# The expert tiles of a mixture-of-experts stage in two lists, the first of sixteen tiles of three batches

## The edit

The tables of a first list of 16 tiles are made in two slots of the last batch from the ranks of batches 0 to 2; it has full tiles alone, sorted by expert. Tile 0's rows are gathered and turned before the last output product. The sixteen tiles run as soon as their experts are split, and the routing of the last batch is cut in pieces that stand behind the steps of tiles 1 to 14 on each engine. The other 23 tiles form a second list, again sorted over all eight experts. The normalised rows of the last batch are made in place in `acc`; their turned copy and the logits go through `y[:, 1]` and `ps_out`, so tiles 0 to 7 have the single buffer `y[:, 0]`. Three units of the low split move to GpSimd.

```diff
+    EARLY = 16
+    LATE = TILES - EARLY
...
+            12: [(("norm", 0), [("early_counts", 0)]), (("k", 0), [("early_sizes", 0)]), (("q", 0), [("early_map", 0)]),
+                 (("pv", 6), [("early_slots", 0)]), (("v", 3), [("early_read", 0)])],
+            13: [(("k", 0), [("early_experts", 0)])]}
...
+            N - 1: [(("pv", 2), [("early_copy", 0)]), (("pv", 4), [("w_high", 0), ("w_low", 0)]),
+                    (("ot", 0), [("w_high", 1), ("w_low", 1)])],
+            N: [(("pv", 0), [("first_gathers", 0), ("w_high", 2), ("w_low", 2)]), (("pv", 3), [("w_high", 3), ("w_low", 3)]),
+                (("pv", 5), [("w_high", 4), ("w_low", 4)]), (("pv", 7), [("w_high", 5)])],
+            N + 1: [(("o", 3), [("first_tile", 0)])]}
...
+            def gather_hook(j):
+                if j == 9:
+                    make_counts(B - 1)
+                if j == EARLY:
+                    pool.wait_ge(slots_ready, 2)
+                    pool.wait_ge(last_h_stored, 16)
+                    pool.wait_ge(gains_stored, 16 * B)
+                if j == EARLY + 3:
+                    pool.wait_ge(experts_listed, 2)
...
+            def ahead_of_silu(j):
+                if 3 <= j < 3 + QT:
+                    turn_copy(j - 3)
+                if j == 9:
+                    second_exp(B - 1)
...
+            def behind(j):
...
+                if 1 <= j < 4:
+                    w_low(WEIGHT_UNITS - 4 + j)
...
+                if j == 7:
+                    convert(c)
...
+                    pick_first(c, logits[:])
+                elif j == 8:
+                    pick_second(c)
+                elif j == 9:
+                    gains(c)
+                elif j == 10:
+                    read_ranks(c)
+                    place(c)
+                elif j in (11, 12):
+                    for i in range(MARKS // 2):
+                        mark(c, (j - 11) * MARKS // 2 + i)
+                    if j == 12:
+                        map_tiles(d)
+                elif j == 13:
+                    fold(c)
+                elif j == 14:
+                    list_slots(d)
+                    list_experts(d)
...
+            def behind_products(j):
...
+                if 3 <= j < 3 + QT:
+                    logits_of(c, j - 3, y[:, 1], ps_out[:, 0:E])
+                if j in (12, 13):
+                    for i in range(MARKS // 2):
+                        add_mark(c, (j - 12) * MARKS // 2 + i)
...
+    SINGLE = 8
+
+    def y_of(j):
+
+        return 0 if j < SINGLE else j % 2
...
         def down_of(j, parity):
             act.wait_ge(y_done, j + 1)
-            if inside(j, 2, TILES):
-
-                act.wait_ge(y_added[parity], 16 * (j // 2))
-            nc.scalar.activation(y[:, parity], ps_y[parity], ACT.Copy).then_inc(y_ready, 1)
+            former = former_of(j)
+            if former is not None:
+                act.wait_ge(y_added[former % 2], 16 * (former // 2 + 1))
+            nc.scalar.activation(y[:, y_of(j)], ps_y[parity], ACT.Copy).then_inc(y_ready, 1)
```

More of the change, by code:

```diff
@@ L196, in desk @@
             view["whole"] = whole
-            marks = MARK_RING * P // 2
+            marks = (LAST_RING if last else MARK_RING) * P // 2
             sizes = dict(mark=QT * E, chosen=CHOICES * QT * E, picked=(QT + 1) * E, place_of=QT * E, marked=CHOICES * QT * E,
@@ L202, in desk @@
                 view.update(slices(consts[:, 2 * P + COUNTS:], minus_p=TILES, begins=E, lower=E * E))
-                sizes.update(of_experts=E, begin=1, tile_of=TILES, end=E, lowest=E * E, ended=TILES * E,
-                             expert=TILES, edge=TILES, slot_pad=TILES)
+                sizes.update(of_experts=E, begin=1, tile_of=TILES, end=E, expert=LATE, edge=LATE, slot_pad=TILES)
             view.update(slices(temps, **sizes))
+            if last:
+                view.update(slices(view["in_tile"], ended=LATE * E, lowest=E * E))
             view["sum_of"], view["picked_end"] = view["picked"][:, 0:QT * E], view["picked"][:, QT * E:]
@@ L217, in flamingo_block, with ring_of @@
         slot_desk = desk(xn_flat[:, 0:500], xn_flat[:, 1900:1900 + COUNTS].bitcast(I32), xn_flat[:, 500:1900], False)
-        last_desk = desk(last_counts[:], last_hT[:].rearrange("p t d -> p (t d)")[:, 0:COUNTS + TABLE_COUNTS].bitcast(I32), acc_flat, True)
+        last_desk = desk(acc_flat[:, 0:500], tile_rows[:, 4 * D - 300:4 * D - 300 + COUNTS + TABLE_COUNTS].bitcast(I32),
+                         acc_flat[:, 500:QT * D], True)
+        EARLY_COUNTS = EARLY + 2 * E + E * E
+        early = slices(xn_flat[:, 1320:1900], whole=EARLY_COUNTS, minus_p=EARLY, begins=E, reached=E, lower=E * E,
+                       full=E, products=E * E, end=E, first=E, begin=1, is_full=1, tile_of=EARLY, ended=EARLY * E,
+                       token=EARLY, sum=EARLY, expert=EARLY, edge=EARLY, pad=EARLY)
+        early["counts"] = xn_flat[:, 1320 + EARLY_COUNTS:1320 + 2 * EARLY_COUNTS]
+        early["masks"] = xn_flat[:, 1320 + EARLY_COUNTS + EARLY:1320 + 2 * EARLY_COUNTS]
+        early["found"] = early["token"]
+        def ring_of(c):
+            return LAST_RING if c == B - 1 else MARK_RING
         def desk_of(c):
@@ L477, in steps_of @@
             for table, wanted in ((PREPARATION, next_batch(n)), (ROUTING, routed_batch(n))):
-                if wanted is not None:
+                if wanted is not None and (table is PREPARATION or n % H < 12 or wanted == B - 2):
                     for before, added in table.get(n % H, []):
@@ L670, in _ @@
         def _(pool):
+            tile_programs = tiles["gpsimd"](pool, EARLY, T - SQ)
             nc.gpsimd.memset(ident[:], 0.0).then_inc(ident_zero, 1)
@@ L751, in _ @@
                 w_low(u)
[L752 to L755, removed]
+            tile_programs["gather"](2, 0)
+            first = UNITS_OF_POOL + UNITS_AMONG
+            for u in range(first, first + 3):
+                w_low(u)
+            pool.wait_ge(weights_low_pool, UNITS_OF_POOL + 3)
+            pool.wait_ge(experts_ready, EXPERTS_AMONG)
+            pool.sem_inc(experts_ready, 1)
+            def gather_hook(j):
[3 more added lines that the diff above has]
+                    pool.wait_ge(slots_ready, 2)
+                    pool.wait_ge(last_h_stored, 16)
+                    pool.wait_ge(gains_stored, 16 * B)
+                if j == EARLY + 3:
+                    pool.wait_ge(experts_listed, 2)
+            tile_programs["run"](gather_hook)
         @block.scalar
         def _(act):
+            tile_programs = tiles["scalar"](act)
             for one, source in ((gate, g_xattn), (ffn_gate, g_ffn)):
@@ L885, in _ @@
             nc.scalar.activation(spare, eps, ACT.Sqrt).then_inc(table_swapped, 1)
-            for u in range(6, 13):
+            for u in range(6, 12):
                 w_high(u)
+            act.wait_ge(out_done, QT * N)
+            tile_programs["hT_of"](0, 0)
             h_std(B - 1)
@@ L890, in _, with turn_copy, behind_silu @@
             nc.scalar.dma_start(x2_v[B - 1], acc[:]).then_inc(acc_moved, 16)
[L891 to L900, removed]
-                w_high(u)
[L902 to L905, removed]
+            nc.scalar.activation(spare, eps, ACT.Silu).then_inc(table_swapped, 1)
+            for u in range(12, 21):
+                w_high(u)
+            def turn_copy(t):
+                c = B - 1
+                act.wait_ge(hT_done, QT * c + t + 1)
+                if t:
+                    act.wait_ge(logits_done, QT * c + t)
+                high(y[:, 1], ps_out[:], hT_ready)
+            def ahead_of_silu(j):
[3 more added lines that the diff above has]
+                    second_exp(B - 1)
+            def behind_silu(j):
+                if j in (1, 2):
+                    for u in (range(21, 23) if j == 1 else range(23, WEIGHT_UNITS)):
+                        w_high(u)
+            act.wait_ge(hT_ready, QT * (B - 1))
+            tile_programs["run"](ahead_of_silu, behind_silu, lambda: act.wait_ge(logits_done, QT * B))
         @block.vector
         def _(dve):
+            tile_programs = tiles["vector"](dve)
             nc.vector.memset(eps[:], EPS).then_inc(consts_ready, 1)
@@ L1027, in fold, with early_sizes @@
                 nc.vector.tensor_tensor(token_of[:], token_of[:], route_banks(c)[1][:, 0:P], ALU.add).then_inc(folded, 1)
+            def early_sizes():
+                d = early
+                dve.wait_ge(early_made, 4)
+                step(nc.vector.tensor_copy(d["counts"], d["whole"].bitcast(I32)))
+                step(nc.vector.tensor_scalar(d["masks"], d["masks"], 0.0, None, ALU.is_ge))
+                step(nc.vector.tensor_scalar(d["full"], base[:], 1.0 / P, -0.5 * (P - 1) / P, ALU.mult, ALU.add))
+                step(nc.vector.tensor_scalar(d["full"], d["full"], ROUND, None, ALU.add))
+                step(nc.vector.tensor_scalar(d["full"], d["full"], -ROUND, None, ALU.add))
```

(168 more changed lines are left out.)

162 lines of the change are left out of this document (85 added, 77 removed).

## The program it belongs to

```python
x = x + jnp.tanh(g_xattn[0]) * _L0_xattn_ref(_layernorm(x, axis=-1), ctx_2048, Wq, Wk, Wv, Wo)   # per batch
x = x + jnp.tanh(g_ffn[0]) * _L0_ffn_ref(_layernorm(x, axis=-1), router_gate, expert_gate_up, expert_down)

# _L0_ffn_ref, hidden_states [2048, 512]
logits = hs @ router_gate.T                       # [2048, 8]
topk_scores, topk_idx = top_k(softmax(logits), 2) # scores normalised to a sum of 1
order = argsort(ids_f); token_slots = order % T   # pairs sorted by expert
for e in range(8):                                # rows of expert e alone
    inter = inter + where(m, x, 0) @ expert_gate_up[e]      # [512, 2*256]
h = up * silu(gate)                               # even and odd columns
for e in range(8):
    out_rows = out_rows + where(m, h, 0) @ expert_down[e]   # [256, 512]
out = zeros.at[token_slots].add(out_rows * scores_sorted[:, None])
```

## Where the time went without the edit

| | |
|---|---|
| median of 3 runs | 2117.41 us (2114.99 to 2118.32) |
| the profiled execution | 2115.07 us, its span 2113.1 us |
| mean granted TensorE clock | 0.988 |
| busy: TensorE | 2042.2 us (97%) |
| busy: VectorE | 1484.5 us (70%) |
| busy: ScalarE | 1097.6 us (52%) |
| busy: GpSimd | 810.1 us (38%) |
| first product of the first tile | 1903.14 us from the span's start |
| last copy to `y` | 2107.53 us |

### Profiler output for the unedited kernel

How to read it: one execution, slowest core, us unless ns; L and a number is a source line. 1 busy time by engine, 2 the same in 40 slices (tenths; PEclk the granted TensorE clock), 3 DMA queues, 4 the chain that set the end, 5 groups by cost and what they waited for, 6 DMA issues and landing times.

```text
span 2113.1 us, 29496 instructions
## 1 busy us (share of the span) xinstructions
PE 2042.2 (97%) x10502; PEld 1717.9 (81%) x10502; DVE 1484.5 (70%) x2202; ACT 1097.6 (52%) x1975; POOL 810.1 (38%) x560
## 2 busy tenths in 40 slices
PE   7999999999999999999999999999999999859998
PEld 6888888888888888888888888888888888747776
DVE  5777667777777778776777787776677686683332
ACT  4555555565555555555655554655555545553333
POOL 1333333363333333443333333443333333344544
PEclk9999999999999999999999999999999999969999
DMA  4656544545666544547555445545454544644554
GB/s 135 150 128 146 130 120 103 127 107 151 147 149 146 135 110 103 127 115 183 118 144 143 121 109 132 124 108 147 109 129 118 135 101 102 184 173 81 101 95 73
DMA packets 247855, 267.25 MB, mean 126 GB/s; under 512 B 101080, under 2 KB 183000, under 8 KB 247712
## 3 DMA queue, kind: packets, MB, share of 16 engines
q1 hardware_dynamic: 236816, 241.35, 46.3%
q0 software_dynamic: 9552, 21.93, 5.3%
q10 hardware_dynamic: 1344, 2.10, 0.3%
HBM read 113.16 MB, written 21.82 MB: 64 GB/s over the span
## 4 chain that ended last, share of the span: by engine, by line
PE 85%; DVE 6%; DMA 4%; issue 2%; ACT 1%; SPq 1%; POOL 0%; POOLq 0%; DVEq 0%; ACTq 0%
PE ps_proj L22 14%; PE ps_proj L24 13%; PE ps_proj L23 13%; PE ps_scores L22 6%; PE ps_scores L23 6%; PE ps_scores L24 6%; PE ps_oT L22 5%; PE ps_oT L23 5%; PE ps_oT L24 5%; PE ps_out L22 3%; PE ps_out L24 2%; PE ps_out L23 2%; DMA tile_rows<-h_rows,tile_rows 1%; DVE pT_lo L922 1%; DMA out_dram<-e_y,tile_rows 1%
## 5 line engine op out<-in xcount | busy, mean ns | idle before, releaser
L711 POOL TENSOR_TENSOR pT_lo<-moved,pT_hi 128x512 fp32r<-128x512 f32 x252 | 326.6, 1307 | 666.1 <-ACT pT_hi L766 628.8
L816 ACT ACTIVATE probs<-ps_scores,neg_max 128x1024 f32<-128x1024 f32 x252 | 281.4, 1117 | 130.9 <-DVE neg_max L1089 111.1
L1089 DVE TENSOR_REDUCE neg_max<-ps_scores 128x1 f32<-128x1024 f32 x256 | 313.4, 1224 | 35.1 <-PE ps_scores L24 23.5
L1096 DVE STREAM_TRANSPOSE blocks<-probs 128x1024 f32<-128x1024 f32 x252 | 311.2, 1235 | 0.0
L766 ACT ACTIVATE pT_hi<-moved 128x512 fp32r<-128x512 f32 x504 | 277.6, 625 | 42.7 <-DMA moved<-blocks 34.4
L22 PE MATMUL ps_proj<-wvp_hi,ctxT_hi 128*128 128x256 f32 x1024 | 291.2, 284 | 7.5 <-DVE kT_second_lo L922 5.5
L24 PE MATMUL ps_proj<-wvp_hi,ctxT_lo 128*128 128x256 f32 x1024 | 290.2, 283 | 0.0
L23 PE MATMUL ps_proj<-wvp_lo,ctxT_hi 128*128 128x256 f32 x1024 | 290.0, 283 | 0.0
L922 DVE TENSOR_TENSOR v_lo<-ps_proj,v_hi 128x256 fp32r<-128x256 f32 x256 | 106.1, 414 | 160.2 <-ACT v_hi L766 159.3
L22 PEld LDWEIGHTS ps_proj<-wvp_hi,ctxT_hi 128*128 128x128 f32 x1024 | 195.9, 191 | 17.7 <-DVE kT_second_lo L922 5.4
L22 PE MATMUL ps_oT<-pT_hi,v_hi 128*128 128x512 f32 x512 | 204.3, 399 | 4.0 <-DVE pT_lo L922 3.9
(11 more groups left out here) (277 smaller groups left out, 4369.7 us busy)
## 6 DMA issues: line engine op xcount, KB each, us to landing
moved<-blocks SPq DMA_DIRECT2D x1008, 128.0 KB, 2.4
wqk_raw<-in_L_xattn_Wk_dram SPq DMA_DIRECT2D x64, 256.0 KB, 3.4
wqk_raw<-in_L_xattn_Wq_dram SPq DMA_DIRECT2D x64, 256.0 KB, 3.2
wv_raw<-in_L_xattn_Wv_dram SPq DMA_DIRECT2D x32, 512.0 KB, 4.9
wo_raw<-in_L_xattn_Wo_dram SPq DMA_DIRECT2D x64, 256.0 KB, 2.6
w_raw<-_ffn_expert_gate_up_dram SPq DMA_DIRECT2D x16, 512.0 KB, 6.5
stage<-in_ctx_dram SPq DMA_DIRECT2D x96, 64.0 KB, 2.4
stage<-in_x_dram SPq DMA_DIRECT2D x4, 1024.0 KB, 5.8
```

Of the source, the lines that this page charges most:

```text
L711: nc.gpsimd.tensor_tensor(out, whole, high.bitcast(F32), ALU.subtract).then_inc(ready, 1)
L816: nc.scalar.activation(probs[:, i % 2] if n < N - 1 else last_probs[:, i], ps_scores[i % 2][:], ACT.Exp, bias=neg_max[:, ring, i:i + 1], a ...
L1089: nc.vector.tensor_reduce(neg_max[:, ring, i:i + 1], ps_scores[i % 2][:], AX_X, ALU.max, negate=True).then_inc(max_ready, 1)
L1096: nc.vector.transpose(blocks[:, :, i].rearrange("p c k j -> p k c j"), probs[:, i % 2].rearrange("p (k c j) -> p k c j", c=NB, j=BLK)).the ...
```

## Expected

TensorE was taken to wait ahead of the tiles, then be busy throughout undisturbed tiles (4.9 us each). Terms -26.6 + 10.5 + 3 + 1.5 + 2.5 + 3 + 1 = -5.1 us gave 2112.3 us; range 2103 to 2123 us, 8 cases in 10.

## On the chip

Change in run time: +0.21%.

| | before | after |
|---|---|---|
| median of 20 runs each | 2117.82 us | 2121.74 us |
| ratio to the kernel before, 95% interval | | 1.0021 (1.0014 to 1.0028) |
| span of the profiled execution | 2113.1 us | 2120.7 us |
| first product of tile 0 | 1903.14 us | 1893.26 us |
| copy 0 of a tile to `y` | 1914.48 us | 1906.00 us |

The kernel got slower, by 3.9 us. The two profiled executions differ by 7.6 us, more than the medians, and the stages add up to that: -8.5 (copy 0) + 13.5 + 2.6 + 0 = 7.6 us.

What follows compares the result with a forecast made beforehand.

Steps and rivals of the forecast that it cites:

- the estimate that the first product comes at 1876.5 us: Ahead of tile 0: with the last batch's routing off the path, TensorE's first product comes 26.6 us earlier.
- The single buffer: Tiles 0 to 7: each copy waits for the former add, 6.5 us a tile, 10.5 us more over copies 0 to 8.
- the logits and the turns of the last batch: In tiles 0 to 7: they hide in the 10.5 us lost to the single buffer, with no term of their own.
- ranks and marks: Behind copy 8, on TensorE: ranks, marks and the slot product add 3 us.
- table loads: Behind copy 8, on ScalarE: two table loads around the exponential add 1.5 us.
- the first gather of the second list: Behind copy 8: the wait for this gather adds 2.5 us.
- more changes of expert: In the two lists: five more changes where it counts, some 0.6 us each by held-up gathers, 3 us.
- The tables of the first list: In two attention slots ahead of the tiles: the new work costs 1 us.
- The way to the other side: First tiles stretch to 8 us, second list comes later: end near 2125 us; slower by over 0.2% had chance 0.24.

## Review

### Why the prediction was wrong

The prediction was 2112.3 us, 5.1 us faster; measured were 2121.74 us, 3.9 us slower.

**The main cause: GpSimd and VectorE gain next to nothing by splitting weights side by side, so tile 0 started 9.9 us earlier and not 26.6.** The step that failed is the estimate that the first product comes at 1876.5 us, with VectorE making its seven low parts from 1868 us on while GpSimd makes its eleven until 1872.4 us. It came at 1893.26 us. Of the 16.7 us that are missing 5.8 are an attention that ended later (of which below; 1 us was predicted for it, as a term of its own), and 10.9 the start itself. GpSimd's seven splits in a row ran from 1860.41 to 1876.64 us, and a VectorE instruction on 128x4 elements, of 0.23 us when free, stood beside them from 1863.14 to 1876.68 us; everything that leads to VectorE's own splits waits behind it, and these then ran alone, six in 6.90 us. The stalled instruction was the first face of this, not all of it: with GpSimd held back until it was done, it took 0.23 us, but then VectorE's splits took 2.67 us each beside GpSimd's instead of 1.14 us, the first product moved by only 3.2 us (1.7 us if counted from the last split of Wo), and the kernel took 2120.95 us. With six of GpSimd's units given to VectorE, and its last three behind them, the first product came at 1884.15 us, 6.2 us nearer to the last split of Wo than in the kernel after, and the kernel took 2116.66 us, 1.0003 of the kernel before: the measured loss was gone. (With two buffers `y` as well, and the rows of the last batch normalised one tile earlier, it took 2113.34 us, 0.9976 of the kernel before.) The other 4.7 of the 10.9 us do not come back by this, as VectorE then makes thirteen units one after the other in 14.82 us, where seven in 8.0 us were predicted beside GpSimd's eleven.

The trace of before had the warning in it (its timeline; the GpSimd row is from a wider window):

```profile
1858.25 14.18 POOL L711 TENSOR_TENSOR weights<-w_raw,weights 128x1024 fp32r<-128x1024 f32 x6
1858.30 2.38 DVE L1115 TENSOR_SCALAR row_gate<-row_inv,columns 128x4 f32<-128x4 f32 x1
...
1866.20 1.55 DVE L959 CAST last_counts<-last_hT 128x243 f32<-128x243 int32 x1
...
1868.00 4.71 DVE L952 TENSOR_SCALAR last_h<-acc,ln_mv,ln_rstd 128x512 f32<-128x512 f32 x2
```

There the same small instruction took 2.38 us and ended with GpSimd's split at 1860.68 us, a cast took 1.55 us and two row normalisations 4.71 us, all beside GpSimd, and VectorE's seven splits (8.04 us) ran only after GpSimd's end at 1872.43 us. The durations were read from there and their conditions were not.

The Trainium skill, "SBUF — State Buffer", section "Who interferes with whom", says that "only the shared port pair causes contention, and it's an exclusive lock": VectorE has a second pair of SBUF ports in common with GpSimd, whoever issues first keeps it for the whole instruction, and a VectorE instruction with two SBUF inputs, or a copy, cast or tensor_scalar in its fast modes, needs it. The traces agree in which instructions stretch beside a GpSimd split: TENSOR_TENSOR with both inputs in SBUF (2.67 us instead of 1.14), TENSOR_SCALAR (13.54 instead of 0.23) and CAST (1.55), while the updates of `acc`, which read PSUM, kept their 0.75 us. They go further in how long: by the lock of one instruction the 128x4 product could have begun at the end of the split under way, and it came in only five splits later, when GpSimd's run was over. The measurement decides.

**The single buffer: mechanism right, what runs beside it undersized.** Predicted were 52 us for copies 0 to 8 where they took about 41.5; they took 55.47 where they took 41.98. Copy and add alternate at 6.3 us a tile. The kernel before with the single buffer and nothing else lost 8.1 us in these copies and 6.1 us of its time (2122.80 against 2116.70 us). The prediction also let the logits and the turns of the last batch hide in it for nothing; that failed: 5.4 us more were lost than with the buffer alone (13.5 - 8.1), in steps where the pieces of the last batch and the last low parts run, and with two buffers and the split on VectorE copies 0 to 8 still took 51.2 us, 9.2 more than before the change. The two costs overlap in part: the buffer is worth 8.1 us alone, and 5.6 us where the pieces run beside it.

**The rest of the tiles: overestimated.** Predicted were 10 us behind copy 8, for ranks and marks (3), table loads (1.5), the first gather of the second list (2.5) and more changes of expert (3). Copies 8 to 38 took 2.6 us more: 1.4 up to copy 13, under the pieces that are left, and 1.8 in the next step, less 0.6 behind it. The gather is that step: it took 6.95 us, 2.0 more than a tile, and the chain of waits shows GpSimd kept from it for 2.8 us:

```profile
1984.47 1.59 POOL out_dram L1693
1986.06 2.80 issue
...
1989.08 3.43 DMA tile_rows<-h_rows,tile_rows
```

The changes of expert cost nothing extra that shows: copies 14 to 38 took 120.5 us, and 121.1 us before. What TensorE waited for gathers from copy 8 on, first in the kernel before (1957 to 2112 us), then in the one after (1962 to 2120 us), where 1.8 of the 4.4 us are the first gather of the second list:

```profile
PE ps_scores L1583 <- DMA tile_rows<-h_rows,tile_rows: 3.2, 3, 1.4
```

```profile
PE ps_scores L1791 <- DMA tile_rows<-h_rows,tile_rows: 4.4, 6, 1.8
```

**The tables of the first list: undersized.** Predicted was 1 us for the work in two attention slots. The period of the slot with most of it went from 27.83 to 30.70 us, 2.9 us more. Part of it is again the two engines. Timeline and waits of the kernel after:

```profile
1764.27 2.40 POOL L750 TENSOR_TENSOR wqk_lo<-wqk_raw,wqk_hi 128x1024 fp32r<-128x1024 f32 x1 [1.27 <-ACT wqk_hi L829]
...
1764.67 2.03 DVE L1132 TENSOR_SCALAR stage<-stage 128x16 f32<-128x16 f32 x1
```

```profile
PE ps_out L1558 <- DVE stage L1132: 1.4, 1, 1.4
PE ps_out L22 <- DVE acc L1267: 0.7, 1, 0.7
```

The instruction that makes the tile map, 0.16 us for its neighbours, ended at 1766.70 us with GpSimd's split (1766.67), and TensorE waited 1.4 us for it. The last slots took another 1.2 us, with two gathers between GpSimd's splits; in the five other kernels with these gathers the same stretch was 0.1 to 1.3 us longer than before, so the size is uncertain and the cause not shown. A further 1.6 us between the profiled executions arose in slots that the change doesn't touch, and is not put down to it.

**The way to the other side** that the prediction named, the single buffer with in-order ScalarE and a late second list, came in part only: the first tiles took 6.9 us each (55.47 / 8) and not 8, and the second list came no later than predicted. That the start itself would come late was not among its ways. The measured sum is, from the profiled executions: 9.9 us earlier at the first product, 1.4 lost again before copy 0 (12.7 us after it instead of 11.3), 13.5 in copies 0 to 8 and 2.6 behind, 7.6 us in all, where the medians differ by 3.9 us.

What stays open: how the 5 to 9 us that copies 0 to 8 lose beside the buffer in the first tiles divide among the turned rows, the logits and the last low parts; and why in one case VectorE got in after one GpSimd split (kernel before) and in two others only after the whole run.

### What to carry to other kernels

When work is moved onto the head of the critical path, read not only how long each engine's part took but beside what it ran: two spans that stood one after the other may exclude each other. A tiny instruction with a long duration, ending when an instruction of the other engine ends, is the mark of it; look for it in the trace of before. Removing the stall that shows may only uncover the same exclusion further on, so test by taking the work off one of the two engines.

### What the runs showed of the hardware

- VectorE can be kept out for a whole run of GpSimd instructions, not only for one: 13.54 and 13.59 us in two kernels, in a run of splits of 2.33 us each that followed each other without a gap; and in the kernel before it got in at the first boundary.
- A split of 128x1024 takes VectorE 1.14 us (thirteen in 14.82 us) and GpSimd 2.3 us (seven in 16.23 us, three in 7.02 us) while the other splits nothing. Side by side three of each took 10.1 us, from 1879.70 to 1889.83 us in the kernel with GpSimd held back.
- Tile 0 began at the lower clock of TensorE in every kernel, with 0.63 us for a product behind the first, and 0.39 us later in the tile or in the next. Products stand 0.43 us apart at the lower clock and 0.23 us at the higher. The lower clock lasted into the seventh product of tile 0 in the kernel before, into the tenth in the kernel after, and over the first twelve with the split on VectorE, where a start 9.1 us earlier than in the kernel after gave a copy 0 only 8.4 us earlier.
- In the same kernel the clock fell once more among the tiles, to 0.83 in the stretch from 1900 to 1910 us, where seven products in a row took 0.53 to 0.63 us:

```profile
1880.00:1890.00 10.00, 5.85 (x16) 4.55 (x16) 3.96 (x4) 0.28 (x2) 5.91 (x3) 0.51 0.01 2
1890.00:1900.00 10.00, 7.07 (x34) 5.33 (x33) 4.27 (x10) 4.62 (x9) 3.00 (x3) 1.00 0.10 27
1900.00:1910.00 10.00, 8.51 (x36) 6.71 (x35) 5.21 (x10) 3.29 (x6) 5.47 (x4) 0.83 0.40 64
```

  The column behind POOL is the granted clock, 1.00 for 2.4 GHz and 0.50 for 1.2 GHz. The stage ahead of the fall had TensorE busy for 7.07 of 10 us; in the kernel after, stages with 7.98, 8.17 and 7.52 us were followed by none. What made it fall is not shown.
